# A fused attention and expert layer: pair 0's x transposed by TensorE, and GpSimd, order and bank changes

### What is the reference?

```python
xn = layernorm(x)                              # x: 8 sequences, 512 tokens, 128 features
# attention part
q, k, v = split(rms_norm(xn) @ w_qkv.T)
q, k = rms_norm(q), rms_norm(k)
w = exp(k)
y = sigmoid(q) * cumsum(w * v) / (cumsum(w) + 1e-6)
u, g = split(y @ w_swiglu.T)
attn = xn + (u * silu(g)) @ w_out.T
# expert part: 8 groups of tokens, 8 experts, 2 chosen, capacity 64
probs = softmax(xg @ w_router)                 # xg is xn, by group
dispatch = one_hot(priority, 64)               # priority: rank in the expert's queue, by cumsum
combine = probs[..., None] * dispatch
expert_in = einsum('gth,gtec->gech', xg, dispatch)
h = gelu(einsum('gech,ehf->gecf', expert_in, wi))
ffn = einsum('gech,gtec->gth', einsum('gecf,efh->gech', h, wo), combine)
out = x + attn + ffn
```

### Which lines change?

For pair 0 alone TensorE transposes xn in float32 into two banks; ScalarE copies the high half into xnT and VectorE the low half, and the two DMA transposes of pair 0 are left out. GpSimd rounds experts 1, 3, 5 and 7 of wi, ScalarE the other four. GpSimd's first round has an order of its own: xh of pair 0 is made at its end. The two small weights are loaded ahead of wi. Dummy matmuls come in fourteen groups of two in place of six groups of two or three. All engines' lists and most banks are ordered anew in the middle and last rounds; of these only a part is shown.

```diff
+        WI_BY_ACT, WI_BY_POOL = (0, 2, 4, 6), (1, 3, 5, 7)
...
-        WARM_B, WARM_N = (7, 5, 4, 6, 5, 2), (3, 3, 3, 3, 2, 2)
+        WARM_B, WARM_N = (3, 0, 5, 3, 1, 6, 0, 0, 1, 1, 2, 4, 2, 4), (2, 2, 2, 2, 2, 2, 2, 2, 2, 2, 2, 2, 2, 2)
...
 # SyncE, first_round
                 load_w_in()
+                load_w_gate()
                 load_wi()
-                load_w_gate()
-                transpose_x(0, 0)
-                transpose_x(0, 1)
                 load_wo()
                 transpose_D(0)
...
 # TensorE
+            def first_transpose(g):
+                pe.wait_ge(ident_ready, 1)
+                pe.wait_ge(xn_ready[g], 1)
...
+                for j in range(J):
+                    mm = pe.transpose(bank[XP_B[g]][:, j * P:(j + 1) * P], xn[:, g * J + j], ident[:])
+                mm.then_inc(xp_done[g], 1)
...
             def dispatch(n, g, m):
                 pe.wait_ge(D_ready, n + 1)
+                if n == 0:
+                    pe.wait_ge(xlo_ready[g], 1)
...
 # TensorE, first_round
                 keep_clock(0)
                 turn_w_in()
                 keep_clock(1)
+                turn_w_gate()
                 keep_clock(2)
+                first_transpose(1)
+                first_transpose(0)
+                project(0, 1, 0)
                 keep_clock(3)
+                route(0)
                 keep_clock(4)
-                turn_w_gate()
                 project(0, 0, 0)
                 project(0, 0, 1)
-                route(0)
-                project(0, 1, 0)
+                keep_clock(5)
+                project(0, 1, 1)
                 project(0, 0, 2)
-                project(0, 1, 1)
+                project(0, 0, 3)
+                keep_clock(6)
+                keep_clock(7)
+                positions(0)
                 project(0, 1, 2)
-                project(0, 0, 3)
-                positions(0)
-                keep_clock(5)
+                keep_clock(8)
+                keep_clock(9)
+                keep_clock(10)
+                keep_clock(11)
                 project(0, 1, 3)
+                keep_clock(12)
+                keep_clock(13)
...
 # TensorE, middle_round
+                dispatch(b, 0, 0)
                 dispatch(b, 1, 0)
-                dispatch(b, 0, 0)
                 turn_w(b, 0)
                 turn_eq(b, 0)
+                dispatch(b, 0, 1)
                 dispatch(b, 1, 1)
+                turn_w(b, 1)
+                gates(b)
                 turn_kv(b, 0)
-                turn_w(b, 1)
-                dispatch(b, 0, 1)
-                gates(b)
+                expert_up(b, 0)
                 turn_eq(b, 1)
...
 # ScalarE
+            def first_high_xT(g):
+                act.wait_ge(xp_done[g], 1)
+                nc.scalar.activation(xnT[g][:, 0], bank[XP_B[g]][:], ACT.Copy).then_inc(xTh_ready[g], 1)
...
 # ScalarE, first_round
                 copy_w_in()
+                copy_w_gate()
+                first_high_xT(1)
+                first_high_xT(0)
                 round_wi(0)
-                round_wi(1)
                 round_wi(2)
-                round_wi(3)
-                copy_w_gate()
-                round_wi(4)
                 copy_qkv(0, 0, 0)
-                round_wi(5)
                 copy_qkv(0, 0, 1)
                 copy_qkv(0, 1, 0)
+                copy_qkv(0, 0, 2)
+                copy_qkv(0, 0, 3)
                 exp_logits(0)
-                copy_qkv(0, 0, 2)
+                round_wi(4)
                 copy_qkv(0, 1, 1)
-                copy_qkv(0, 0, 3)
                 copy_qkv(0, 1, 2)
                 round_wi(6)
                 copy_qkv(0, 1, 3)
-                round_wi(7)
                 exp_qk(0, 0)
                 exp_qk(0, 1)
...
 # VectorE
+            def first_low_xT(g):
+                dve.wait_ge(xTh_ready[g], 1)
+                nc.vector.tensor_tensor(xnT[g][:, 1], bank[XP_B[g]][:], xnT[g][:, 0], ALU.subtract).then_inc(xT_first[g], 1)
...
 # VectorE, first_round
                 rest_w_in()
+                normalise_x(0, 1)
                 normalise_x(0, 0)
-                normalise_x(0, 1)
-                rest_wi(0)
-                rest_wi(1)
-                rest_wi(2)
                 rest_w_gate()
-                rest_wi(3)
-                rest_wi(4)
+                first_low_xT(1)
+                first_low_xT(0)
                 copy_logits(0)
                 choose_first(0)
                 choose_second(0)
+                rest_wi(0)
+                rest_wi(1)
                 count(0)
+                rest_wi(2)
                 slots(0)
                 place(0)
-                softmax(0)
+                rest_wi(3)
+                rest_wi(4)
                 rest_wi(5)
                 rest_wi(6)
+                softmax(0)
                 rest_wi(7)
...
 # GpSimd
+            def round_wi(e):
+                pool.wait_ge(wi_in, 16)
+                nc.gpsimd.tensor_scalar(wi_hi[:, e], wi_sb[:, e], 0.0, 1.0, ALU.add, ALU.mult).then_inc(wi_hi_by_pool, 1)
...
+            def first_round():
+                variance(0)
+                deviation(0)
+                square_of_xn(0)
+                add_x(0)
+                rms_of_xn(0)
+                round_wi(1)
+                round_wi(3)
+                counts_before(0)
+                round_wi(5)
+                mean_squares(0, 0)
+                rms(0, 0)
+                mean_squares(0, 1)
+                rms(0, 1)
+                round_wi(7)
+                halves_p(0)
+                high_x(0, 0)
+                weigh_v(0, 0)
+                low_x(0, 0)
+                high_x(0, 1)
+                low_x(0, 1)
+                weigh_v(0, 1)
+
+            def middle_round(a):
                 variance(a)
                 deviation(a)
+                high_x(a, 0)
                 square_of_xn(a)
-                high_x(a, 0)
                 low_x(a, 0)
```

More of the change, by code:

```diff
@@ L150, in layer @@
         WT_B = (1, 2, 5, 6, 7, 4)
[L151 to L157, removed]
-        WARM_B, WARM_N = (7, 5, 4, 6, 5, 2), (3, 3, 3, 3, 2, 2)
-        ACC_B = (7, 4)
+        LOGITS_B, POS_B, GATE_B = 4, 1, 5
+        PROJ_B = ((4, 5, 2, 1), (0, 6, 0, 3))
+        TW_B, TKV_B, TQ_B = (0, 4), (0, 4), (1, 7)
+        U_B, V_B = (1, 5), (0, 4)
+        WI_BY_ACT, WI_BY_POOL = (0, 2, 4, 6), (1, 3, 5, 7)
+        EIN_B = ((6, 7), (3, 2))
+        HID_B = (2, 1, 3, 2, 0, 7, 2, 5)
+        EO_B = (6, 3, 6, 3)
+        XP_B = (1, 2)
+        WARM_B, WARM_N = (3, 0, 5, 3, 1, 6, 0, 0, 1, 1, 2, 4, 2, 4), (2, 2, 2, 2, 2, 2, 2, 2, 2, 2, 2, 2, 2, 2)
+        ACC_B = (7, 5)
         x_in = sems("x_in", G)
@@ L282, in middle_round @@
                 transpose_x(a, 1)
+                store(b, 1)
+                transpose_D(a)
                 store(b, 0)
-                transpose_D(a)
-                store(b, 1)
             def last_round():
@@ L314, in _ @@
             HALVES = ((0, 0), (1, 0), (0, 1))
+            def first_transpose(g):
+                pe.wait_ge(ident_ready, 1)
+                pe.wait_ge(xn_ready[g], 1)
+                if g == 0:
+                    pe.wait_ge(wT_copied, 3)
+                    pe.wait_ge(wT_rest_ready, 3)
+                if g == 1:
+                    pe.wait_ge(wT_copied, 3)
+                    pe.wait_ge(wT_rest_ready, 3)
+                for j in range(J):
+                    mm = pe.transpose(bank[XP_B[g]][:, j * P:(j + 1) * P], xn[:, g * J + j], ident[:])
+                mm.then_inc(xp_done[g], 1)
             def keep_clock(i):
@@ L318, in keep_clock @@
                     pe.wait_ge(const_ready, 4)
-                if i == 1:
+                if i == 2:
                     pe.wait_ge(wT_copied, 3)
                     pe.wait_ge(wT_rest_ready, 3)
+                if i == 4:
+                    pe.wait_ge(xT_first[0], 1)
+                    pe.wait_ge(xTh_ready[0], 1)
                 if i == 5:
+                    pe.wait_ge(wT_copied, 6)
+                    pe.wait_ge(wT_rest_ready, 5)
+                if i == 6:
+                    pe.wait_ge(qkv_read[1], nth(0, J, 0))
+                if i == 8:
+                    pe.wait_ge(counted_ready, 0 + 1)
+                if i == 10:
+                    pe.wait_ge(qkv_read[0], nth(0, J, 2))
+                if i == 11:
                     pe.wait_ge(qkv_read[0], nth(0, J, 0))
@@ L330, in route @@
                     pe.wait_ge(router_lo_ready, 1)
-                pe.wait_ge(xnT_in[0], 16 * n + 16)
-                pe.wait_ge(xnT_in[1], 16 * n + 16)
+                if n == 0:
+                    pe.wait_ge(xT_first[0], 1)
+                else:
+                    pe.wait_ge(xnT_in[0], 16 * n)
+                if n == 0:
+                    pe.wait_ge(xT_first[1], 1)
+                else:
+                    pe.wait_ge(xnT_in[1], 16 * n)
                 if n == 0:
@@ L348, in project @@
                     pe.wait_ge(wT_rest_ready, 3)
-                pe.wait_ge(xnT_in[g], 16 * n + 16)
```

(132 more changed lines are left out.)

77 lines of the change are left out of this document (32 added, 45 removed).

### What does the profiler show before the change?

The page is one execution under the profiler, slowest core; times in us unless marked ns, Lnnn a source line. Parts: engine busy times, 40 slices in busy tenths (PEclk is TensorE's granted clock), DMA queues, the critical chain, the costliest instruction groups (busy, mean ns, idle before and its releaser), DMA issues.

```text
span 163.2 us, 4964 instructions
## 1 busy us (share of the span) xinstructions
PE 147.1 (90%) x1774; PEld 110.7 (68%) x1774; DVE 131.0 (80%) x332; ACT 121.4 (74%) x363; POOL 80.3 (49%) x126
## 2 busy tenths in 40 slices
PE   3394984899998999999999999999999999999991
PEld 0122431489885687798865897997847968988790
DVE  1788739499999995989998986999989956999531
ACT  3208987999937999899539999897389999893200
POOL 5388059970792269804860869118905695000000
PEclk9999567799999999999999999999999999999999
DMA  4986892912033004970060019910520079000004
GB/s 146 269 324 129 231 286 41 215 56 84 0 63 70 0 8 105 216 197 4 0 129 4 0 47 189 252 39 0 82 50 2 4 170 218 6 4 0 4 0 129
DMA packets 36472, 15.39 MB, mean 94 GB/s; under 512 B 25440, under 2 KB 34400, under 8 KB 36448
## 3 DMA queue, kind: packets, MB, share of 16 engines
q1 hardware_dynamic: 36448, 15.08, 38.6%
HBM read 6.69 MB, written 2.10 MB: 54 GB/s over the span
## 4 chain that ended last, share of the span: by engine, by line
PE 61%; POOL 10%; issue 10%; DVE 8%; DMA 6%; ACT 2%; SPq 1%; POOLq 0%; DVEq 0%; ACTq 0%
PE bank L537 14%; PE bank L512 10%; PE bank L561 7%; PE bank L380 6%; DMA wi_sb<-in_L_ffn_wi_dram 6%; PE bank L467 5%; PE bank L446 5%; POOL rqk L1305 4%; PE bank L552 4%; PE bank L401 2%; PE bank L341 2%; PE bank L413 2%; PE bank L423 2%; DVE wi_lo L883 2%; POOL kv L1311 2%
## 5 line engine op out<-in xcount | busy, mean ns | idle before, releaser
L537 PE MATMUL bank<-wo_sb,hid 128*64 128x128 f32 x512 | 31.5, 276 | 0.0
L537 PEld LDWEIGHTS bank<-wo_sb,hid 128*64 128x64 f32 x512 | 27.6, 137 | 2.6 <-issue 1.4
L764 ACT ACTIVATE hid<-bank 128x512 f32<-128x512 f32 x32 | 18.8, 597 | 10.7 <-PE bank L512 9.9
L512 PE MATMUL bank<-ein_hi,wi_hi 128*128 128x128 f16 x128 | 22.9, 220 | 0.1
L380 PE MATMUL bank<-w_in,xnT 128*128 128x384 f16 x96 | 21.1, 357 | 1.9 <-issue 1.6
L512 PE MATMUL bank<-ein_lo,wi_hi 128*128 128x128 f16 x128 | 22.8, 219 | 0.0
L512 PE MATMUL bank<-ein_hi,wi_lo 128*128 128x128 f16 x128 | 22.8, 219 | 0.0
L704 ACT ACTIVATE sq<-bank 128x128 f32<-128x128 f32 x64 | 18.6, 326 | 4.3 <-PE bank L380 4.3
L722 ACT ACTIVATE eqw<-qkv,rqk 128x128 f32<-128x128 f32 x64 | 19.4, 413 | 1.1 <-POOL rqk L1305 1.1
L467 PE MATMUL bank<-D,xh 128*128 128x512 f16 x64 | 17.2, 408 | 2.1 <-DVE D L983 2.1
L1305 POOL TENSOR_TENSOR rqk<-msq,minus_half 128x8 f32<-128x8 f32 x8 | 15.5, 1939 | 0.6
(11 more groups left out here) (112 smaller groups left out, 352.6 us busy)
## 6 DMA issues: line engine op xcount, KB each, us to landing
xs<-in_L_attn_x_dram SPq DMA_DIRECT2D x8, 256.0 KB, 3.3
wi_sb<-in_L_ffn_wi_dram SPq DMA_DIRECT2D x1, 2048.0 KB, 9.3
out_dram<-out_sb SPq DMA_DIRECT2D x8, 256.0 KB, 2.9
wq_rows<-in_L_attn_w_qkv_dram SPq DMA_DIRECT2D x1, 192.0 KB, 3.9
ws_rows<-in_L_attn_w_swiglu_dram SPq DMA_DIRECT2D x1, 128.0 KB, 8.5
xnT<-xh SPq DMA_TRANSPOSE x8, 3.1
wo_rows<-in_L_attn_w_out_dram SPq DMA_DIRECT2D x1, 64.0 KB, 8.6
DT<-D SPq DMA_TRANSPOSE x4, 7.1
```

Of the source, the lines that this page charges most:

```text
L512: mm = pe.matmul(bank[HID_B[e]][:, f], (wi_hi, wi_lo)[w_half][:, e, f], (ein_hi, ein_lo)[in_half][:, e].rearrange("p g c -> p (g c)"), sta ...
L537: mm = pe.matmul(bank[EO_B[ep]][a * C:(a + 1) * C, g * H:(g + 1) * H], hid[(2 * ep + a) % 4][:, k, g, :], wo_sb[:, 2 * ep + a, k, :], star ...
L764: nc.scalar.activation(hid[e % 4][:].rearrange("p k g c -> p (k g c)"), bank[HID_B[e]][:], ACT.Gelu_apprx_tanh).then_inc(hid_ready, 1)
```

### What were the times without the change?

| what | value |
|---|---|
| time, median of three | 164.59 us |
| the profiled execution: time, and span in the profile | 164.92 us, 163.2 us |
| busy: PE, DVE, ACT, POOL | 147.1, 131.0, 121.4, 80.3 us |
| granted TensorE clock, 16 to 20, 20 to 24, 24 to 28, 28 to 32 us | 0.57, 0.58, 0.85, 0.73 |
| the same, 32 us to the end | 1.00 |
| second half of xn normalised (DVE L907 ends) | 11.81 us |
| wi rounded from (ACT L692), after its DMA | 12.22 us |
| first `project` (PE L380) | 15.06 us |
| first copy of q, k, v starts (ACT L704), last ends (ACT L707) | 15.90, 26.50 us |
| logits of pair 0 copied (DVE L917) | 17.90 us |
| D of pair 0 written (DVE L983) | 24.24 to 26.53 us |
| exponentials of q and k (ACT L722) begin | 28.07 us |

### Did it help?

The kernel now needs 7.9% more time.

The changed kernel takes 177.0 us (median of four, 175.94 to 177.98); the kernel before, timed beside it, 164.52 us. The ratio is 1.079, with a 95% interval of 1.068 to 1.090: 12.5 us slower. Ratios compare only executions in the faster of a kernel's two states, while medians take them all, so a ratio need not be the quotient of the medians. The profiled execution took 177.29 us, with a span of 175.6 us against 163.2.

What follows compares the result with a forecast made beforehand. TensorE was taken to set the time, its start held by GpSimd's late xh: first turn of w 6.5 us later, less 1 us in later rounds, about 5 us more: 169.6 us, range 164.0 to 171.8.

Steps and rivals of the forecast that it cites:

- What would bound the start: Before TensorE's stream: the first dispatch waits for xh's late low halves; first turn of w near 37, 6.5 us later.
- GpSimd's queue: First round: GpSimd's steps one after another, 6.8 us from near 27, so the first dispatch starts near 33.8 us.
- ScalarE's copies of q, k and v: First round: eight copies, two roundings and the exponential of the logits on ScalarE end near 27 us.
- the late rms of xn: First round: behind the residual's sum (2.36 us), rms comes at about 16.2; ScalarE's copies start no earlier than 15.90.
- The low clock behind the idle time: First dispatches: after some 8 us of near idleness TensorE's clock is low; the second dispatch ends near 37 us.
- Less 1 us in the later rounds: Middle and last rounds: TensorE hardly waits after 32 us, so reordering can give back about 1 us.
- The logits: First round: with x's transposes ahead and GpSimd's rounding off their way, they come some 3 us earlier than 17.90.
- The faster outcome: Start: GpSimd's powers about 3 us sooner, TensorE's stream near 28, time about 162 us; faster by over 2%: 0.10.

### Why was the prediction wrong?

The prediction said slower, 169.6 us with 164.0 to 171.8 as its range. The direction held; the time was 177.0 us. About half of the loss lies ahead of TensorE's stream (5.96 us), where the prediction had it, and half in the three middle rounds (6.4 us), where it had a small gain.

**The main cause of the loss is GpSimd's order in the first round.** The change makes pair 0's xh (the two float16 halves of xn) last on GpSimd, TensorE's first dispatches need it, and TensorE stands idle for 7.65 us until the low half is done at 32.94 us. With xh made early again, and nothing else undone but the place of the residual's sum, the kernel took 167.99 us instead of 177.0: of 12.5 us over the kernel before, 2.4 remain, each against the kernel before timed beside it (164.52 and 165.59). The first middle round, too, became 1.4 us shorter by this edit.

**What would bound the start: right, and nearly rightly sized.** The prediction let GpSimd's queue hold the first dispatch until near 33.8 us and TensorE's first turn of w until near 37, 6.5 us late. Measured: 33.05, 36.53 and 5.96 us late. Two errors cancel in part: ScalarE's copies of q, k and v, behind which the queue starts, ended at 25.7 us and not near 27, and the queue took 7.1 us and not 6.8. One step was right in its number alone. The prediction let the late rms of xn, which stands behind the residual's sum, hold the first of these copies at about 16 us. It did start at 16.00, but the rms had ended at 15.00, and TensorE's project released the copy; with xh early the rms ended at 11.14 and the copy still started at 15.46, behind ScalarE's roundings of wi. The low clock behind the idle time came as well: TensorE stood idle from 25.40 us on, and the granted clock was 1.00 until 27 us, 0.82 from there to 28, 0.50 (1.2 GHz) to 36 and 0.77 to 40. The Trainium skill ("TensorE: Matmul & The Clock Gate", "Part 1: The HAM clock gate") says that the gate follows how busy the array has lately been; the trace agrees, with 0.50 granted behind that idle time.

**"Less 1 us in the later rounds": this step failed.** The prediction read from TensorE's waits of the kernel before, 1.4 us in all after 32 us, that the new orders of the middle and last rounds could only give back about that much. They can also take. The three middle rounds grew by 1.86, 1.59 and 2.98 us, 6.4 together, and the last round by nothing: put at 1 us less and measured at 6.4 more, this term is the whole miss. The nearly gapless TensorE was the outcome of the old orders, and no bound on what new ones cost; the prediction priced no row of the new middle lists. Its sum has a slip besides: 164.59 + 6.5 - 1 is 170.1, and it gave 169.6.

**How the middle rounds lost it.** GpSimd took the high half of xh ahead of the squares, the small steps that lead to the rms of xn. It waited 1.24 us for xn with the squares undone and ended the rms late, the more so as its power took 2.78 us instead of 1.64. ScalarE's first copy waits for the rms, and `route` (the router's product), whose bank is now that of the first project, waits for the copy: 1.14 and 1.15 us in the first two rounds. In the third, `project` waited 0.87 us for the transposed x instead, and at a granted clock of 0.51 took 2.78 us for 1.64. Beside it the output product waited 0.55 to 1.28 us for s, the gate's product on VectorE, which has the scan of the second kv ahead of it. In rounds two and three these waits, less the 0.56 and 0.30 us of waits before, and that slow project add up to the growth.

With the squares first again the wait of `route` fell to 0.36 us and that for s grew by about 0.85; the time fell by 1.4 us alone. With s put ahead of the scan as well, a third wait of 0.92 us came and nothing was gained (177.11 us). So neither wait was the cause by itself. With the squares first VectorE has no gap from xn to the copy of the logits, and needs 10.5 to 10.6 us for that stretch, where it needed 9.3 before: the scan of 1.21 us now stands in it. When the scan and its turn on TensorE went back to the early part of the round, with the squares first and xh early, the stretch took 9.4 us, the second and third round 35.0 and 35.3 us against 35.7 and 36.0 with the squares first alone, and the kernel 166.52 us, 1.1% above the kernel before (0.5 to 1.8%). That VectorE held these rounds rests on these rows; in the time, 1.1% is not clear of the 1.7% (0.8 to 2.5%) with xh early alone.

**What was not it.** The split inverse on ScalarE adds two table loads of 1.28 us to each middle round; without them the kernel took 177.25 us, no less.

**What the change did give.** The logits came at 14.95 us instead of 17.90, as forecast. With xh early and the clock kept, the first turn of w stood at 27.70 us, 2.9 earlier than before. The faster outcome that the prediction also named, about 162 us, needed that start and middle rounds no longer than before; with xh early, the squares first and the scan early the rounds were still 35.0 to 35.3 us instead of 33.9 to 34.3.

**What stays open.** With xh early, the squares first and the scan early, the three middle rounds still need 3.3 us more than before. They show as TensorE's waits for s (0.75 us twice), for the transposed x (0.45 twice), for y (0.34 and 0.56), and in the first round for kv (0.51) and a gelu on ScalarE (0.43), against 1.4 us of all waits before. Which of the other swaps or banks brings them was not parted: with xh early and the old middle lists on the new banks the kernel took 181.29 us, as TensorE then waited up to 2.6 us for VectorE to read a bank that the old order frees late.

### What carries over to other kernels?

Before anything is moved to the end of an engine's list, add up that list from its rows up to the step that the bottleneck waits for: an engine that is busy half the span can still be the last one to finish a step. An engine without gaps tells that the present orders fit, so a change of many orders and banks at once needs a price for each list; here the lists that were not priced cost 6.4 us. When one wait is taken away and another grows by as much, look for the engine that has no idle time in that stretch.

### What did the runs show of the hardware that was not expected?

GpSimd and VectorE slow each other in places. VectorE's four instructions of one half of xn took 1.12 us in the changed kernel's middle rounds, while GpSimd waited or did its small squares for most of the time. With the squares first the second half of xn ran beside GpSimd's halves of xh and took 1.95 us. GpSimd's power of 128x8 took 1.63 to 1.65 us in all middle rounds of the kernel before. It took 2.78 where VectorE's mix and cast of y ran beside it (it ended 0.1 us after the cast), and 3.69 in the first round of the kernel before, where it began 0.1 us after the writing of D on VectorE and ended 1.50 us after it. Who starts first matters there: in the changed kernel the power began 0.84 us ahead of the writing of D and took 2.11 us.

The Trainium skill ("SBUF — State Buffer", "SBUF: two separate sides") says that GpSimd and certain VectorE instructions share a pair of ports as an exclusive lock, so that one stands still while the other holds it. The durations of GpSimd's power and of xn agree in direction. The writing of D does not show it: it took 2.29 us in both orders, also where the power had started first. No run here took such an overlap alone.
